# A four-layer mixture-of-experts kernel: the shared expert's first up product moved between the routers' transposes of layers 3 and 4

## The chip, the cores and the metric

The kernel runs on one core of one Trainium2 chip. The metric is the device time of one execution in microseconds (us). Lower is better. The engines are TensorE (PE in the rows; PEld is its weight load), VectorE (DVE), ScalarE (ACT), GpSimd (POOL) and SyncE (SP), which issues most of the DMAs.

## What is computed

The reference is four layers, each `x = x + ffn(cond(x, side, cond))`. `cond` is a scan over time in both directions that gives a factor g, multiplied by sigmoid(x). `ffn` is a mixture of experts over 1024 tokens of width 256. Layers 3 and 4, which the change touches, read (cut):

```python
# layer 3: E = 16, K = 2, F = 176        layer 4: E = 8, K = 2, I = 512
logits = flat @ gate_w.T                 # router
probs = softmax(logits)
_, top_idx = top_k(logits + expert_bias, K)      # layer 4: top_k(probs), no bias
top_w = probs at top_idx, divided by their sum
for e in range(E):
    out += combine[:, e] * swiglu(flat, w_gate[e], w_up[e], w_down[e])
out += swiglu(flat, sw_gate, sw_up, sw_down)     # the shared expert, every token
```

Layers 1 and 2 have 16 and 8 routed experts with four and two choices for a token and no shared expert.

## The kernel before

The code is written by hand for each engine. Every engine runs its instructions in the order in which they stand, and semaphores tie the engines together. The 1024 tokens are eight tiles of 128 rows, and for the router they go in four parts of two tiles (`PARTS = 4`).

A layer after the first goes like this:

1. *Sum and r.* SP reads the two accumulators of the layer before from DRAM, part by part (L419). VectorE adds them into `x_sb` (`add_up`, L339), ScalarE takes the sigmoid of each part (L843), and VectorE multiplies it with g into `r_sb` (`make_r`, which shows as L1057 `route<-route`).
2. *Router logits.* For each part TensorE transposes r (`transpose_x`, L602: four 128x128 transposes into the part's PSUM bank `xT_ps[h]`), ScalarE copies the bank to SBUF (`copy_xT`, L852), and TensorE multiplies with the router's weights (`logits`, L610). Ahead of the first transposes stand 52 matmuls on constants that no one reads (`keep_busy(52)`, L590, into bank 7), four more ahead of part 1 and two ahead of part 2. Logits of part h - 1 stand behind the transposes of part h. The last logits release VectorE.
3. *Ranking.* VectorE copies the logits (L1221 or L1224), takes the best values and their indices (L1226, L1231), and makes a 0/1 mask (L1238). It then makes the shifted logits (L1057 `gates`), of which ScalarE takes the exponential (L954).
4. *Positions.* TensorE waits for the mask and sums it up into positions and counts (L684 to L688). VectorE turns these into slots and one-hot matrices, and TensorE makes of them the table of tokens for each block (L702). GpSimd gathers the blocks' rows from DRAM (L534).
5. *The shared expert* (layers 3 and 4). It goes over the eight tiles in three lagged steps on TensorE: `shared_up` (L627, gate and up product into `h_ps`), `shared_transpose` (L636) and `shared_down` (L644, into the banks of y). ScalarE applies silu (`shared_function`, L924), copies the up half (L930) and the transposed product (L938), and copies y out (L948). GpSimd multiplies silu and up for the first tiles (L549), VectorE for the later ones. `SHARED_STEPS = {2: (2, 5), 3: (1, 3)}` says which steps stand ahead of the positions, which between the positions and the table of tokens, and which behind.
6. *The blocks.* 124 blocks of 128 rows in all layers, each with its own expert: transpose (L726), up (L745), transpose (L756), down (L768), scaling (L1016), scatter-add to DRAM (L543).

The eight PSUM banks are shared: `lg_ps` is bank 0, `aT_ps` bank 1, `h_ps` banks 2 to 5, `y_ps` banks 6 and 7. The shared expert's up product of layer 3 goes to bank 2 for tile 0 and bank 3 for tile 1; that of layer 4 fills banks 2 and 3 with each tile. Before, the transposes of parts 2 and 3 stand in banks 2 and 3 too.

In ScalarE's order `shared_function(0)` stands behind the four copies of the transposed parts and ahead of the gates' exponential (L954). Silu, exponential and sigmoid each bring their own table load.

The lines of TensorE's order that the change touches:

```python
for h in range(1, PARTS):
    if h < 3:
        keep_busy([4, 2][h - 1])
    transpose_x(h)
    logits(h - 1)
logits(PARTS - 1).then_inc(s_lg, 1)
```

Behind them stands, in layers 3 and 4, a wait for the shared expert's weights and `shared_steps(l, 0, SHARED_STEPS[l][0], shared)`.

Of the kernel before, what the change touches and what calls it, by code (L numbers as in the profile page):

```python
# [94 lines left out]
def build(nc, x, fsideT, cond, wkv_w, wkv_u, wl, w2tail, gate_w, norm_wc, gate_b, b1, b2, router_scale, expert_scale, expert_bias, out):  # L95
    ctx = ExitStack()
    with ctx:
# [3 lines left out]
        def sem(name):  # L101
            return ctx.enter_context(nc.semaphore(name))
# [21 lines left out]
        W2_LOADED, W3_LOADED = 16 * (1 + L[2].slots), 32 * (L[3].slots - LATE)  # L124
# [89 lines left out]

        ps = [ctx.enter_context(nc.psum_tensor(f"ps{n}", [P, 512], F32)) for n in range(8)]
        tT_ps, aT_ps, h_ps, y_ps = ps[0], ps[1], ps[2:6], ps[6:8]
        xT_ps = [ps[1], ps[4], ps[2], ps[3]]
        g_ps = ps[5]
        lg_ps, pos_ps, map_ps = ps[0], ps[5], ps[0]
        count_ps = pos_ps[:, NT * 16:NT * 16 + 16]  # L220
# [8 lines left out]
        s_w = [sem(f"weights{l}_loaded") for l in range(LAYERS)]  # L229
# [31 lines left out]
        s_early = sem("weights3_partly_loaded")  # L261
# [42 lines left out]
        SHARED_STEPS = {2: (2, 5), 3: (1, 3)}  # L304
# [4 lines left out]
        def act_made(l, j):  # L309

            m = SHARED_STEPS[l][1]
            earlier = [SHARED_STEPS[k][1] for k in SHARED_STEPS if k < l]
            return (s_sham, sum(earlier) + j + 1) if j < m else (s_shav, sum(NT - k for k in earlier) + j - m + 1)

        def shared_steps(l, lo, hi, parts):
            for n in range(lo, hi):
                for lag, part in enumerate(parts):
                    if 0 <= n - lag < NT:
                        part(n - lag)
# [12 lines left out]
        def xT_tile(c, j):  # L332
            tiles = NT // PARTS
            return xT[:, j // tiles, c, j % tiles * P:(j % tiles + 1) * P]
# [234 lines left out]
        def _(pe):  # L569
            pe.wait_ge(s_const, 12)  # L570

            def transpose_pair(q):
                bank = ps[2 + q.p % 2] if q.l == 0 else g_ps
                pe.wait_ge(s_g, q.n + 1)
                if q.n >= 2:
                    pe.wait_ge(s_gst, q.n - 1 if q.l == 0 else q.n)
                for i in range(2):
                    for j in range(2):
                        mm = pe.transpose(bank[:, (2 * i + j) * P:(2 * i + j + 1) * P], nd[q.l][q.p][:, 0, i, :].rearrange("p (t s) -> p s t", s=2)[:, j, :], ident[:, :])  # L579
                mm.then_inc(s_gtr, 1)  # L580

            def keep_warm(n):

                for _ in range(n):
                    pe.matmul(y_ps[1][:, 0:2 * P], iota2[:, 0:P // 2, :].rearrange("p s w -> p (s w)"), iota2[:, :, :].rearrange("p s w -> p (s w)"), start=True, stop=True)

            def keep_busy(n):

                for _ in range(n):
                    pe.matmul(y_ps[1][:, 0:512], ones[:, :], bias_hi[:, 0:512], start=True, stop=True)  # L590

            for l, ly in enumerate(L):
                F, E, K, H = ly.first, ly.E, ly.K, ly.H

                def transpose_x(h):

                    pe.wait_ge(*((s_gst, h // 2 * 2 + 2) if l == 0 else (s_xin, PARTS * l + h + 1)))
                    tiles = NT // PARTS
                    for c in range(C):
                        for j in range(tiles):  # L600
                            at = (c * tiles + j) * P
                            mm = pe.transpose(xT_ps[h][:, at:at + P], r_sb[:, h * tiles + j, c * P:(c + 1) * P], ident[:, :])  # L602
                    mm.then_inc(s_xtr, 1)

                def logits(h):

                    pe.wait_ge(s_xTa, PARTS * l + h + 1)
                    for j in range(h * NT // PARTS, (h + 1) * NT // PARTS):
                        for c in range(C):
                            mm = pe.matmul(lg_ps[:, j * E:(j + 1) * E], xT_tile(c, j), gw[l][:, c, :], start=(c == 0), stop=(c == C - 1))  # L610
                    return mm
# [6 lines left out]
                def shared_up(j):  # L618
                    apart = 1 if ly.up > 512 else 2
                    if j >= apart:  # L620

                        pe.wait_ge(*((s_shf, base + j + 1 - apart) if j - apart < SHARED_STEPS[l][1] else act_made(l, j - apart)))
                    cols = [(0, ly.up)] if ly.up <= 512 else [(0, 512), (512, 512)]
                    for n, (o, w) in enumerate(cols):
                        to = h_ps[j % 2 if len(cols) == 1 else n]
                        for c in range(C):
                            mm = pe.matmul(to[:, 0:w], xT_tile(c, j), W[l][:, E, w1_at(c) + o:w1_at(c) + o + w],  # L627
                                           start=(c == 0), stop=(c == C - 1))
                    mm.then_inc(s_shh, 1)
# [18 lines left out]
                shared = [shared_up, shared_transpose, shared_down]  # L648

                if l == 0:  # L650
                    for p in range(3):
                        transpose_pair(Pair(0, p))
                    transpose_x(0)
                    transpose_x(1)
                    keep_warm(12)
                    transpose_pair(Pair(0, 3))
                    pe.wait_ge(s_const_dve, 1)
                    logits(0)
                    logits(1)
                    transpose_x(2)  # L660
                    transpose_x(3)
                    logits(2)
                    logits(3).then_inc(s_lg, 1)
                else:
                    pe.wait_ge(s_y, F)
                    keep_busy(52)
                    pe.wait_ge(s_gst, PAIRS_PER_LAYER * (l + 1))
                    if l == 1:
                        pe.wait_ge(s_const_dve, 2)
                    transpose_x(0)  # L670
                    for h in range(1, PARTS):
                        if h < 3:
                            keep_busy([4, 2][h - 1])
                        transpose_x(h)
                        logits(h - 1)
                    logits(PARTS - 1).then_inc(s_lg, 1)
                if ly.shared:
                    pe.wait_ge(*((s_w[2], W2_LOADED) if l == 2 else (s_early, W3_LOADED)))
                    shared_steps(l, 0, SHARED_STEPS[l][0], shared)

                if l == 1:
                    keep_busy(5)
# [115 lines left out]
        def _(sc):  # L798
# [99 lines left out]
            for l, ly in enumerate(L):  # L898
# [33 lines left out]
                def shared_copy(j):  # L932
                    a = j % 2
                    sc.wait_ge(s_shtr, base + j + 1)
                    if j >= 2:
                        sc.wait_ge(s_shmm, base + j - 1)
                    full = len([w for _, w in ly.chunks if w == P])
                    mark = sc.activation(aT[:, a, 0:full, :].rearrange("p j n -> p (j n)"), aT_ps[:, 0:full * P], ACT.Copy)  # L938
                    for n, (_, w) in enumerate(ly.chunks):
                        if w < P:  # L940
                            mark = sc.activation(aT[0:w, a, n, :], aT_ps[0:w, n * P:(n + 1) * P], ACT.Copy)
                    mark.then_inc(s_shaT, 1)
# [48 lines left out]
                def copy_act(r):  # L991

                    g = F + r
                    sc.wait_ge(s_atr, g + 1)
                    if g >= 2:
                        sc.wait_ge(s_ymm, g - 1)
                    full = len([w for _, w in ly.chunks if w == P])
                    mark = sc.activation(aT[:, g % 2, 0:full, :].rearrange("p j n -> p (j n)"), aT_ps[:, 0:full * P], ACT.Copy)
                    for j, (_, w) in enumerate(ly.chunks):
                        if w < P:  # L1000
                            mark = sc.activation(aT[0:w, g % 2, j, :], aT_ps[0:w, j * P:(j + 1) * P], ACT.Copy)
                    mark.then_inc(s_aT, 1)
# [415 lines left out]
```

## Time and profile before

| | |
|---|---|
| runs of the kernel before | 756.35 us median of 3 (749.79 to 757.75) |
| the profiled execution's own time | 758.38 us |
| its span, first to last instruction | 756.6 us |
| TensorE busy | 638.5 us, 84% of the span |
| VectorE, ScalarE, GpSimd busy | 388.1, 315.1, 350.2 us |
| mean granted TensorE clock | 0.955 of full speed |

The span leaves out 1.8 us that the execution's own time holds. Rows of the timeline give the start in us from the span's start, the duration, the engine, the line, the operation with what it writes and reads, how many instructions were merged, and in brackets how long the engine sat idle ahead of it and what ended that. A TensorE product of two float32 operands is listed as two matmuls. The ends of matmuls are modelled, so the start of the next row says more than a row's own duration.

### The profile page before, as it was taken

To read this page: it belongs to the slowest core of one execution; us is meant where nothing else is said; L and a number is where in the kernel's file an instruction comes from. 1 tells how busy PE (TensorE), PEld (TensorE's weight loads), DVE (VectorE), ACT (ScalarE), POOL (GpSimd) and SP (SyncE) were. 2 spreads that over 40 slices of the span, in tenths; PEclk is the share of its full clock that TensorE was granted. 3 is DMA by queue.
4 is the path that set the end of the run, shared out by engine and by line. 5 is a ranking of instruction groups with operands and counts; after the bars stand their busy time and mean duration, and the time that the engine had idled before them with its cause. 6 is when DMAs were issued, how large, how long until landed. Compare 5 with 4: busy or idle time off the path is not lost.

```text
span 756.6 us, 11008 instructions
## 1 busy us (share of the span) xinstructions
PE 638.5 (84%) x2754; PEld 392.0 (52%) x2754; DVE 388.1 (51%) x836; ACT 315.1 (42%) x797; POOL 350.2 (46%) x276
## 2 busy tenths in 40 slices
PE   0047699999999888877898989879989999999990
PEld 0036456666666444544545545545456656666670
DVE  6997678686766165766626264646252122222221
ACT  5676355555545243444425444535352322222220
POOL 2000558888876214776612386766314004444431
PEclk9997999999999989999989997989999999999996
DMA  7996656666655638987353775775693002322226
GB/s 233 432 348 222 222 148 136 151 136 152 136 121 99 155 99 198 285 224 206 51 159 105 232 191 134 176 192 107 173 382 115 28 8 43 50 51 42 36 29 188
DMA packets 65930, 117.24 MB, mean 155 GB/s; under 512 B 13249, under 2 KB 43425, under 8 KB 64721
## 3 DMA queue, kind: packets, MB, share of 16 engines
q1 hardware_dynamic: 42064, 83.18, 32.4%
q0 software_dynamic: 23808, 33.35, 25.2%
q8 instruction: 29, 0.48, 0.2%
q14 instruction: 29, 0.23, 0.1%
HBM read 80.63 MB, written 35.87 MB: 154 GB/s over the span
## 4 chain that ended last, share of the span: by engine, by line
PE 59%; DMA 13%; DVE 11%; issue 6%; POOL 6%; ACT 2%; SPq 2%; ACTq 0%; POOLq 0%; DVEq 0%
PE ps L745 24%; PE ps L768 12%; DMA xg<-xin_dram,idx_map 6%; PE ps L627 5%; POOL acc_dram L543 4%; DMA acc_dram<-yb,idx_map 3%; PE ps L756 3%; PE ps L590 3%; PE ps L644 3%; PE ps L726 3%; POOL xg L534 3%; DMA route<-acc_dram 2%; DMA route<-exp_dram 2%; DVE arena L1057 2%; PE ps L610 2%
## 5 line engine op out<-in xcount | busy, mean ns | idle before, releaser
L543 POOL DMA_INDIRECT acc_dram<-yb,idx_map x124 | 202.0, 1629 | 196.8 <-ACT yb L1016 154.0
L745 PE MATMUL ps<-arena,tT 128*128 x588 | 265.0, 581 | 0.6 <-ACT tT L974 0.6
L534 POOL DMA_INDIRECT xg<-xin_dram,idx_map x124 | 133.5, 1077 | 65.4 <-issue 34.7
L768 PE MATMUL ps<-arena,aT 128*128 (+1 forms) x588 | 156.3, 390 | 0.2 <-issue 0.2
L745 PEld LDWEIGHTS ps<-arena,tT 128*128 128x128 f32 x588 | 108.6, 195 | 79.2 <-issue 70.8
L988 ACT ACTIVATE s<-ps 128x256 f32<-128x256 f32 (+2 forms) x124 | 50.4, 407 | 151.9 <-PE ps L745 151.2
L768 PEld LDWEIGHTS ps<-arena,aT 128*128 128x128 f32 (+1 forms) x588 | 101.1, 193 | 19.5 <-issue 11.2
L1016 ACT ACTIVATE yb<-ps,xg 128x256 f32<-128x256 f32 x124 | 58.8, 475 | 104.7 <-PE ps L768 99.3
L1057 DVE TENSOR_TENSOR act<-s,ps 128x176 f32<-128x176 f32 (+2 forms) x85 | 39.8, 468 | 113.3 <-ACT s L988 69.0
L726 PE MATMUL ps<-ident,xg 128*128 128x128 f32 x248 | 50.3, 285 | 30.5 <-DMA xg<-xin_dram,idx_map 22.4
L756 PEld LDWEIGHTS ps<-ident,act 128*128 128x128 f32 (+1 forms) x294 | 39.2, 139 | 57.0 <-issue 53.3
L1351 DVE COPY aT<-ps 128x512 f32<-128x512 f32 x23 | 15.9, 691 | 93.9 <-PE ps L756 93.9
L726 PEld LDWEIGHTS ps<-ident,xg 128*128 128x128 f32 x248 | 31.7, 143 | 54.5 <-DMA xg<-xin_dram,idx_map 25.4
L590 PE MATMUL ps<-bias_hi,ones 128*128 128x512 bf16 x216 | 53.2, 405 | 2.0 <-ACT yb L1016 2.0
L756 PE MATMUL ps<-ident,act 128*128 128x128 f32 (+1 forms) x294 | 53.5, 277 | 0.0
L579 PE MATMUL ps<-ident,arena 128*128 128x128 f32 x16 | 4.5, 436 | 46.6 <-DVE arena L1112 46.6
L974 ACT ACTIVATE tT<-ps 128x256 f32<-128x256 f32 x77 | 29.1, 378 | 35.0 <-PE ps L726 34.6
L627 PE MATMUL ps<-arena,route 128*128 128x512 f32 (+1 forms) x96 | 42.1, 578 | 1.5 <-ACT act L930 1.5
L1057 DVE TENSOR_TENSOR route<-route 128x512 f32<-128x512 f32 (+1 forms) x48 | 38.5, 823 | 7.3 <-ACT route L843 6.7
L1105 DVE RECIPROCAL route<-route 128x256 f32<-128x256 f32 x24 | 41.8, 1743 | 0.1
L1339 DVE TENSOR_SCALAR act<-ps 128x256 f32<-128x256 f32 x47 | 19.9, 423 | 39.6 <-ACT s L988 39.5
L339 DVE TENSOR_TENSOR x_sb<-x_sb,route 128x512 f32<-128x512 f32 x16 | 10.9, 689 | 55.8 <-DMA route<-acc_dram 55.6
(171 smaller groups left out, 711.6 us busy)
## 6 DMA issues: line engine op xcount, KB each, us to landing
arena<-in_w SPq DMA_DIRECT2D x18, 768.0 KB, 7.5
arena<-in_w SPq DMA_DIRECT2D x4, 3072.0 KB, 22.1
arena<-in_w SPq DMA_DIRECT2D x17, 480.0 KB, 7.0
route<-exp_dram SPq DMA_DIRECT2D x24, 256.0 KB, 4.4
arena<-in_w SPq DMA_DIRECT2D x1, 6144.0 KB, 20.4
exp_dram<-arena SPq DMA_DIRECT2D x4, 1024.0 KB, 5.0
xin_dram<-route SPq DMA_DIRECT2D x16, 256.0 KB, 3.5
acc_dram<-x_sb SPq DMA_DIRECT2D x4, 1024.0 KB, 5.0
```

The source lines that it names most:

```text
L534: pool.indirect_dma_start(out=xg[:, q, 0:ly.row], out_offset=None, in_=xin_dram[l], in_offset=bass.IndirectOffsetOnAxis(ap=idx_map[:, r:r ...
L543: pool.indirect_dma_start(out=acc_dram[l][q], out_offset=bass.IndirectOffsetOnAxis(ap=idx_map[:, r:r + 1].bitcast(U32), axis=0), in_=yb[:, ...
L590: pe.matmul(y_ps[1][:, 0:512], ones[:, :], bias_hi[:, 0:512], start=True, stop=True)
L627: mm = pe.matmul(to[:, 0:w], xT_tile(c, j), W[l][:, E, w1_at(c) + o:w1_at(c) + o + w], start=(c == 0), stop=(c == C - 1))
L726: mm = pe.transpose(tT_ps[:, c * P:(c + 1) * P], xg[:, g % RING, c * P:(c + 1) * P], ident[:, :])
L745: mm = pe.matmul(to[:, 0:w], tT[:, g % 2, c, :], W[l][:, bass.ds(e, 1), w1_at(c) + o:w1_at(c) + o + w].rearrange("p o n -> p (o n)"), star ...
L756: mm = pe.transpose(aT_ps[0:w, j * P:(j + 1) * P], act[:, g % 2, o:o + w], ident[:, :])
L768: mm = pe.matmul(y_ps[g % 2][:, 0:D], aT[0:w, g % 2, j, :], W[l][0:w, bass.ds(e, 1), w2_at(j):w2_at(j) + D].rearrange("p o n -> p (o n)"), ...
L988: sc.activation(s1[:, at:at + H], h_ps[h_bank(l, g)[0]][:, 0:H], [ACT.Sigmoid, ACT.Gelu, ACT.Silu, ACT.Silu][l], scale=(1.702 if l == 0 el ...
L1016: sc.activation(yb[:, g % YRING, :], y_ps[g % 2][:, 0:D], ACT.Copy, scale=xg[:, g % RING, bass.ds(e + D, 1)]).then_inc(s_y, 1)
L1057: return ve.tensor_tensor(o, a, b, op)
L1105: mark = tick(ve.reciprocal(n_d[:, 1, k - 6, :], n_d[:, 1, k - 6, :]))
```

## The change

In layers 3 and 4 the shared expert's up product of tile 0, with its wait for the weights, moves to just behind the logits of part 0, ahead of the transposes of part 2. The two constant matmuls that stood there stay in layer 2 alone. The shared expert's steps behind the logits begin at 1. In all layers the transposes of parts 2 and 3 go to banks 6 and 7 in place of 2 and 3. Nothing else changes on any engine; behind the place of the change the line numbers are higher by two.

```diff
-        xT_ps = [ps[1], ps[4], ps[2], ps[3]]
+        xT_ps = [ps[1], ps[4], ps[6], ps[7]]
...
                     for h in range(1, PARTS):
-                        if h < 3:
+                        if h == 1 or l == 1 and h == 2:
                             keep_busy([4, 2][h - 1])
                         transpose_x(h)
                         logits(h - 1)
+                        if ly.shared and h == 1:
+                            pe.wait_ge(*((s_w[2], W2_LOADED) if l == 2 else (s_early, W3_LOADED)))
+                            shared_up(0)
                     logits(PARTS - 1).then_inc(s_lg, 1)
                 if ly.shared:
-                    pe.wait_ge(*((s_w[2], W2_LOADED) if l == 2 else (s_early, W3_LOADED)))
-                    shared_steps(l, 0, SHARED_STEPS[l][0], shared)
+                    shared_steps(l, 1, SHARED_STEPS[l][0], shared)
```

TensorE in layer 3 before, from the transposes of part 1 on (bank numbers are those of PSUM; `gw2` are the router's weights, `arena` the experts'):

```order
L602 MATMUL ps4<-ident,route 128x128 x4
L610 MATMUL ps0<-gw2,route 128x16 x4
L590 MATMUL ps7<-bias_hi,ones 128x512 x2
L602 MATMUL ps2<-ident,route 128x128 x4
L610 MATMUL ps0<-gw2,route 128x16 x4
L602 MATMUL ps3<-ident,route 128x128 x4
L610 MATMUL ps0<-gw2,route 128x16 x8
L627 MATMUL ps2<-arena,route 128x352 x2
L627 MATMUL ps3<-arena,route 128x352 x2
```

The same place in the changed kernel:

```order
L602 MATMUL ps4<-ident,route 128x128 x4
L610 MATMUL ps0<-gw2,route 128x16 x4
L627 MATMUL ps2<-arena,route 128x352 x2
L602 MATMUL ps6<-ident,route 128x128 x4
L610 MATMUL ps0<-gw2,route 128x16 x4
L602 MATMUL ps7<-ident,route 128x128 x4
L610 MATMUL ps0<-gw2,route 128x16 x8
L627 MATMUL ps3<-arena,route 128x352 x2
```

The up product of tile 0 takes the place of the two constant matmuls, and that of tile 1 stays behind the last logits.

TensorE in layer 4 before, from the logits of part 0 to the first matmul on the mask:

```order
L610 MATMUL ps0<-gw3,route 128x8 x4
L590 MATMUL ps7<-bias_hi,ones 128x512 x2
L602 MATMUL ps2<-ident,route 128x128 x4
L610 MATMUL ps0<-gw3,route 128x8 x4
L602 MATMUL ps3<-ident,route 128x128 x4
L610 MATMUL ps0<-gw3,route 128x8 x8
L627 MATMUL ps2<-arena,route 128x512 x2
L627 MATMUL ps3<-arena,route 128x512 x2
L684 MATMUL ps5<-mask,before 128x64
```

The same place in the changed kernel:

```order
L610 MATMUL ps0<-gw3,route 128x8 x4
L627 MATMUL ps2<-arena,route 128x512 x2
L627 MATMUL ps3<-arena,route 128x512 x2
L602 MATMUL ps6<-ident,route 128x128 x4
L610 MATMUL ps0<-gw3,route 128x8 x4
L602 MATMUL ps7<-ident,route 128x128 x4
L610 MATMUL ps0<-gw3,route 128x8 x8
L686 MATMUL ps5<-mask,before 128x64
```

Here nothing is left between the last logits and the matmuls on the mask.

## Rows read from the trace of the kernel before

**Rows 1.** Busy time of each engine by stretch, columns as in the first row.

```profile
core 0: us, PE busy (x) PEld busy (x) DVE busy (x) ACT busy (x) POOL busy (x), PEclk, DMA share, GB/s
380.00:400.00 20.00, 19.97 (x107) 11.68 (x108) 5.38 (x9) 7.12 (x10) 1.55 (x1) 0.89 0.59 185
...
572.00:602.00 30.00, 30.00 (x115) 18.93 (x113) 5.02 (x11) 8.04 (x17) 7.72 (x8) 1.00 0.21 63
```

**Rows 2.** TensorE's timeline in layer 3, from the two constant matmuls on.

```profile
395.88 0.59 PE L590 MATMUL ps<-bias_hi,ones 128*128 128x512 bf16 x2
396.31 0.60 PE L602 MATMUL ps<-ident,route 128*128 128x128 f32 x4
...
398.03 1.92 PE L610 MATMUL ps<-gw,route 128*128 128x16 f32 x16
399.79 2.61 PE L627 MATMUL ps<-arena,route 128*128 128x352 f32 x8
...
403.48 0.23 PE L684 MATMUL ps<-mask,before 128*128 128x128 bf16 x1 [0.56 <-DVE mask L1238]
...
406.80 0.44 PE L636 MATMUL ps<-ident,act 128*128 128x128 f32 x2 [1.40 <-POOL act L549]
```

**Rows 3.** The chain that ended last, in layer 3 (start, us, what).

```profile
403.64 0.30 DVE gates L1057
...
404.30 1.28 ACT L924
...
406.20 0.56 POOL act L549
```

**Rows 4.** TensorE's timeline in layer 4, from the two constant matmuls on.

```profile
550.11 0.59 PE L590 MATMUL ps<-bias_hi,ones 128*128 128x512 bf16 x2
550.84 0.66 PE L602 MATMUL ps<-ident,route 128*128 128x128 f32 x4
...
552.62 1.91 PE L610 MATMUL ps<-gw,route 128*128 128x8 f32 x16
554.39 5.38 PE L627 MATMUL ps<-arena,route 128*128 128x512 f32 x8
559.60 0.19 PE L684 MATMUL ps<-mask,before 128*128 128x64 bf16 x1
...
560.94 3.70 PE L627 MATMUL ps<-arena,route 128*128 128x512 f32 x8 [0.79 <-ACT act L930]
564.47 0.60 PE L636 MATMUL ps<-ident,act 128*128 128x128 f32 x4
```

**Rows 5.** VectorE's timeline in layer 4.

```profile
554.57 0.23 DVE L1224 COPY xg<-ps 128x64 f32<-128x64 f32 x1 [2.82 <-PE ps L610]
...
557.06 0.29 DVE L1238 TENSOR_REDUCE mask<-xg 128x64 bf16<-128x128 f32 x1
...
562.48 0.23 DVE L1057 TENSOR_TENSOR gates<-gates,mask 128x64 f32<-128x64 f32 x1 [5.01 <-ACT gates L954]
```

**Rows 6.** ScalarE's timeline in layer 4.

```profile
559.80 0.60 ACT L924 ACTIVATE s<-ps 128x512 f32<-128x512 f32 x1 [5.08 <-PE ps L627]
560.29 0.59 ACT L930 ACTIVATE act<-ps 128x512 f32<-128x512 f32 x1
```

**Rows 7.** Busy time by stretch in layer 4, columns as in rows 1.

```profile
552.00:554.00 2.00, 2.00 (x20) 2.00 (x19) 0.00 (x0) 1.29 (x3) 0.00 (x0) 1.00 1.23 516
...
554.95:558.30 3.35, 3.35 (x6) 1.29 (x5) 2.42 (x27) 0.00 (x0) 0.00 (x0) 0.50 1.09 470
```

**Rows 8.** Layer 2: TensorE's timeline behind the last logits.

```profile
269.67 1.24 PE L590 MATMUL ps<-bias_hi,ones 128*128 128x512 bf16 x5
272.75 0.23 PE L684 MATMUL ps<-mask,before 128*128 128x64 bf16 x1 [1.84 <-DVE mask L1238]
```

**Rows 9.** Layer 2: busy time by stretch, columns as in rows 1.

```profile
267.90:271.60 3.70, 3.01 (x23) 2.15 (x21) 1.68 (x21) 3.47 (x10) 0.55 (x1) 1.00 1.01 367
271.70:278.40 6.70, 5.65 (x29) 2.35 (x30) 5.46 (x32) 1.74 (x3) 1.02 (x1) 0.50 0.01 2
```

## The prediction

> **What bounds the kernel now.** I read the busy time by stretch first, to see which engine fills the two routers that the change touches. In layer 3 TensorE is busy for 19.97 of the 20 us from 380 to 400, and behind layer 4's router, from 572 to 602, for 30.00 of 30 [rows 1]. The reader is to see that TensorE, not VectorE, carries both stretches: where TensorE has no gap, an instruction put into it moves all that is behind it.
>
> Then TensorE's timeline around the place. In layer 3 the two constant matmuls that go take 396.31 - 395.88 = 0.43 us, and the transposes behind them carry no idle mark: part 2 was there already, so there is no gap to fill but these 0.43 us [rows 2]. Behind the logits stand the up products of tiles 0 and 1, then a wait of 0.56 for the mask, and later one of 1.40 for GpSimd's product [rows 2]. The chain of waits says what that second wait hangs on: VectorE's shifted logits, ScalarE's exponential, a table load of 1.28, silu, GpSimd [rows 3]. It begins at the last logits.
>
> In layer 4 the slot is 550.84 - 550.11 = 0.73 us [rows 4]. There the up product of tile 0 stands between the logits and the matmuls on the mask. It takes 559.60 - 554.39 = 5.21 us, though the same product of tile 1 takes 564.47 - 560.94 = 3.53 [rows 4]. VectorE has the mask at 557.06 + 0.29 = 557.35, so TensorE comes to it 2.25 late, and VectorE then sits idle for 5.01 for the gates' exponential, which stands behind the silu of tile 0 in ScalarE's order [rows 5, 6]. That wait is what the change can remove. But from 572 on TensorE alone is the bound [rows 1], so what VectorE gains there counts only as far as TensorE starts tile 1 sooner.
>
> Last the granted clock, the reason for 5.21 in place of 3.53: it is at 2.4 GHz (1.00) from 552 to 554, and at 1.2 (0.50) from 554.95 to 558.30 [rows 7]. TensorE had been busy for the whole of 552 to 554, with the narrow logits. In layer 2, after the same logits, 1.24 of wide constant matmuls and a wait of 1.84 [rows 8], it fell too: 1.00 from 267.90 to 271.60, 0.50 from 271.70 to 278.40 [rows 9].
>
> **The change part by part.** *Banks 6 and 7 for the transposes of parts 2 and 3.* No wait is added. The constant matmuls in bank 7 are TensorE's own and stand ahead, and the first down product comes after the copies. Cost 0, in all four layers.
>
> *The wait for the weights.* It now stands ahead of part 2's transposes, and all of the router is queued behind it. Before, the up products ran without a wait [rows 2, 4], so the weights were there by 399.79 and 554.39. The bound is the move itself: at most 3.9 us in layer 3 and 4.3 in layer 4. I take 0, as nothing marks a late load.
>
> *Layer 3.* The product of tile 0 takes 2.61 / 2 = 1.30 us [rows 2] and replaces 0.43. The last logits, the mask, the shifted logits and GpSimd's product all end 1.30 - 0.43 = 0.87 later. What it leaves behind the logits only widens TensorE's wait for the mask: the removed 1.30 is cover, not path. The transposes of tile 1's product at 406.80 start at 407.67, and all behind them moves with them. If part 2 came late by as much as in layer 4, the slot would be 0.73 and the cost 0.57, the lower end. The clock can add to it: behind the logits there is now 1.30 of wide work in place of 2.61 ahead of a longer wait, which is nearer to layer 2's picture [rows 8] than to the one before. A fall doubles tile 2's up product, 1.30 more, of which the wait of 1.40 hides nearly all. I take 0.3 for the rest, an estimate, between 0 and the 5.21 - 3.53 = 1.7 that the fall in layer 4 cost. Layer 3: +1.2, from 0.6 to 2.6.
>
> *Layer 4.* The product takes 3.53 at 2.4 GHz and replaces a slot of 0.73, so the last logits come 2.80 later, and VectorE has the mask at 557.35 + 2.80 = 560.15. ScalarE meanwhile does its table load of 1.28 [rows 3], silu 0.60 and copy 0.59 [rows 6], together 2.47, behind the copy of part 3, which ends ahead of the last logits at 554.4 + 2.80 = 557.2. It is through by 559.7, so tile 1's up product no longer waits for it. TensorE is empty from 557.2 to 560.15. The matmuls on the mask took 560.94 - 0.79 - 559.60 = 0.55 [rows 4], so tile 1's product starts at 560.70, against 560.94: a gain of 0.24, all that is left of VectorE's 5.01.
>
> Against it stands the clock. The narrow logits with nothing wide behind them and then 2.9 us of nothing are a poorer stretch than either of the two that it fell after [rows 7, 8]. I expect it at 1.2 GHz when the mask comes. The low stretch costs at least nothing and at most a doubling of the mask's matmuls and tile 1's product, 0.55 + 3.53 = 4.1. I take the fall's own row in this layer, 1.7, and 0.3 for the mask's matmuls, an estimate (half of 0.55). Layer 4: -0.24 + 2.0 = +1.8, from -0.2 to +3.9.
>
> On the clock the Trainium skill (TensorE: Matmul & The Clock Gate, "Part 1: The HAM clock gate") says that the throttle follows how busy TensorE has recently been, and falls back after idleness. Rows 7 differ from a plain reading, as the engine had no idle time from 552 to 554 and the clock fell all the same. By the page alone the narrow logits would be harmless, and only the empty stretch ahead of the mask would decide.
>
> **The sum.** 0.87 + 0.3 - 0.24 + 2.0 = 2.9, or 3.0 with the layers rounded as above. Against the profiled execution's 758.4 (span 756.6 and 1.8 around it) that is 761.4. This execution lies 2.0 above the median of 756.35, so for a median I add the 3.0 there: 759.3, or 0.4% slower. The runs before spread over 8 us (749.8 to 757.8), and 1%, some 7.6 us, is about what a measurement of this kernel can tell from no change. I forecast no change within it.
>
> **The rivals.**
>
> *The clock holds in both routers.* For it: before, layer 3 with 2.61 of wide work behind the logits had no fall that TensorE's rows there show, and where a fall lands has some chance in it. Against: two of the rows' three routers fell. Then 0.87 - 0.24 = +0.6, 757.0.
>
> *VectorE's and ScalarE's chain sets the end of layer 4's router.* For it: the idle time of 5.01 [rows 5] is the longest there. Then the gates' exponential would come behind the shifted logits: mask 560.15, 0.2 for these, 0.36 to the end of the exponential as in layer 3 (404.30 - 403.64 - 0.30) makes 560.7 against 562.48, so -1.8; with layer 3's +1.2 it is -0.6, 755.8. Against: TensorE is full from 572 to 602 [rows 1], so a table of tokens that is ready sooner finds it busy.
>
> *The clock stays low far into the shared expert's loop.* This one ends slower. In layer 2 a low stretch lasted 6.7 us although 5.65 of it were busy [rows 9]. Two such stretches in a row in each of the two layers are 13.4 at half speed; of each, waits hide some 3, so (13.4 - 3) / 2 = 5.2 are lost in each layer: 10.4 + 0.87 - 0.24 = +11.0, 767.4, 1.5% slower. It decides from the point where the first products of the loop fail to bring the clock back. Against: in layer 4 the same product at 1.2 GHz was followed by 2.4 GHz, since tile 1 took only 3.53.
>
> *The move does not take place in time*, since the weights come late: up to 3.9 + 4.3 = 8.2 over the forecast, 767.5. Nothing in the rows speaks for it but that they don't show the landing.
>
> **How the numbers follow.** Forecast, both routers late by some tenths to 3 us: 0.56. Clock holds: 0.22. VectorE's chain: 0.12. Clock low for long: 0.07. Weights late: 0.03. The first three lie between 755.8 and 756.35 + 2.6 + 3.9 = 762.9. The runs' own spread, 6.6 below the median and 1.4 above, widens this for a median of a few runs, by 5 below and 2 above: 751 to 765, which leaves out the last two cases and the ends of the others. Faster by over 1% (under 748.8) needs the spread's lower end and more: 0.04. Slower by over 1% (above 763.9) holds the last two cases: 0.10. The rest, 0.86, is within 1%.
>
> **What would show it.** In layer 3: the last logits end 0.9 later after the 52 constant matmuls' end, TensorE's wait for the mask grows to over 1.5, that for GpSimd's product stays. In layer 4: the slot holds a product of about 3.5, the last logits come 2.8 later, TensorE is empty for some 2.9 ahead of the mask, VectorE's 5.01 falls under 1, and tile 1's product runs at 1.2 GHz for part of its time, longer than 3.53. The prediction is wrong if tile 1's product in layer 4 starts and ends sooner than before, counted from the logits of part 0; if the logits of layer 3 come no later; or if the span changes by more than 8 us.

## The result, and the profile after

| | before | changed |
|---|---|---|
| median of 20 executions each | 754.44 us (748.89 to 762.63) | 757.12 us (751.37 to 768.88) |
| ratio, with its 95% interval | | 1.0069 (1.0046 to 1.0093) |
| profiled execution: span, mean granted clock | 756.6 us, 0.955 | 754.6 us, 0.958 |

The changed kernel is slower by 0.7%, 5.2 us by the ratio (3.5 to 7.0), within the 1% that was forecast. The ratio leaves disturbed executions out, the medians don't; they lie 2.7 apart. The two profiled spans cannot be set against each other: the changed one is 2 us shorter, as parts of the program that are equal in both kernels took other times at another clock. From the first block of layer 2 to the logits of part 0 in layer 3, for one, it is 108.63 us at a mean granted clock of 0.94 before and 103.07 at 0.97 after. So lengths are counted here from the logits of part 0 of a layer (start of the first L610) to the layer's first block (start of its first up product, L745 before, L747 after). Before, that is 29.71 us in layer 3 and 54.81 in layer 4. After, it is 30.55 and 57.15: 0.84 and 2.34 longer, 3.2 together.

Layer 3, TensorE's timeline of the changed kernel (answers to [rows 2]):

```profile
393.00 1.43 PE L627 MATMUL ps<-arena,route 128*128 128x352 f32 x4
394.26 0.60 PE L602 MATMUL ps<-ident,route 128*128 128x128 f32 x4
...
395.98 1.92 PE L610 MATMUL ps<-gw,route 128*128 128x16 f32 x16
397.75 1.43 PE L627 MATMUL ps<-arena,route 128*128 128x352 f32 x4
...
401.44 0.23 PE L686 MATMUL ps<-mask,before 128*128 128x128 bf16 x1 [1.69 <-DVE mask L1240]
...
404.77 0.44 PE L636 MATMUL ps<-ident,act 128*128 128x128 f32 x2 [1.40 <-POOL act L549]
```

The product takes 394.26 - 393.00 = 1.26 in place of the 0.43 in [rows 2]. TensorE's wait for the mask grows from 0.56 to 1.69, and the one for GpSimd's product is 1.40 as it was: what was taken from behind the logits left only a longer wait.

Layer 4, TensorE's timeline (answers to [rows 4]):

```profile
544.77 0.96 PE L610 MATMUL ps<-gw,route 128*128 128x8 f32 x8
545.58 3.68 PE L627 MATMUL ps<-arena,route 128*128 128x512 f32 x8
549.10 0.60 PE L602 MATMUL ps<-ident,route 128*128 128x128 f32 x4
...
550.82 1.91 PE L610 MATMUL ps<-gw,route 128*128 128x8 f32 x16
555.88 0.24 PE L686 MATMUL ps<-mask,before 128*128 128x64 bf16 x1 [3.15 <-DVE mask L1240]
...
556.39 6.05 PE L627 MATMUL ps<-arena,route 128*128 128x512 f32 x8
562.28 0.60 PE L636 MATMUL ps<-ident,act 128*128 128x128 f32 x4
```

VectorE's timeline (answers to [rows 5]), and busy time by stretch, columns as in [rows 1] (answers to [rows 7]):

```profile
552.76 0.23 DVE L1226 COPY xg<-ps 128x64 f32<-128x64 f32 x1 [5.55 <-PE ps L610]
...
554.93 0.57 DVE L1059 TENSOR_TENSOR xg<-xg,iota_row 128x128 f32<-128x128 uint32 x1
555.53 0.29 DVE L1240 TENSOR_REDUCE mask<-xg 128x64 bf16<-128x128 f32 x1
...
556.27 0.23 DVE L1059 TENSOR_TENSOR gates<-gates,mask 128x64 f32<-128x64 f32 x1 [0.32 <-ACT gates L956]
```

```profile
550.00:552.00 2.00, 2.00 (x20) 2.00 (x20) 0.00 (x0) 1.30 (x3) 0.00 (x0) 1.00 0.91 393
552.00:554.00 2.00, 0.72 (x7) 0.63 (x6) 1.17 (x14) 1.99 (x3) 0.00 (x0) 1.00 0.92 393
...
554.40:561.10 6.70, 5.22 (x22) 2.64 (x23) 5.76 (x31) 2.45 (x3) 0.95 (x1) 0.50 0.93 345
```

VectorE's wait of 5.01 is down to 0.32, as the change meant. It buys nothing. Tile 1's up product starts 556.39 - 544.77 = 11.62 after the logits of part 0, against 560.94 - 549.30 = 11.64 before. It then takes 562.28 - 556.39 = 5.89, where it took 3.53 in [rows 4]: TensorE stood empty for 3.15, and the clock was at 1.2 GHz from 554.4 to 561.1. These 54.81 us of before hold a fall of the clock too, over tile 0's product [rows 7]; e8 and e4 below set the two orders against each other without one.

### The profile page after: what moved, and what is told of

The parts are those of the page before. It is cut to its first block, busy times and chain, and to the rows that moved or that the text cites. A ratio compares the mean times of both kernels' runs of the same rounds, so it can differ in the third digit from the quotient of the medians.

```text
span 754.6 us, 11000 instructions
## 1 busy us (share of the span) xinstructions
PE 636.0 (84%) x2750; PEld 391.1 (52%) x2750; DVE 387.7 (51%) x836; ACT 314.6 (42%) x797; POOL 351.5 (47%) x276
## 4 chain that ended last, share of the span: by engine, by line
PE 37%; DMA 10%; POOL 6%; issue 6%; DVE 3%; ACT 1%; SPq 1%; ACTq 0%; POOLq 0%; DVEq 0%
PE ps L747 15%; PE ps L770 7%; PE ps L627 5%; DMA acc_dram<-yb,idx_map 4%; DMA xg<-xin_dram,idx_map 4%; POOL acc_dram L543 4%; PE ps L644 3%; POOL xg L534 2%; PE ps L758 2%; PE ps L590 2%; PE ps L728 2%; DMA route<-acc_dram 1%; PE ps L610 1%; PE ps L636 1%; DMA route<-exp_dram 1%
## 5 line engine op out<-in xcount | busy, mean ns | idle before, releaser
L747 PE MATMUL ps<-arena,tT 128*128 x588 | 264.6, 580 | 0.6 <-ACT tT L976 0.6
L747 PEld LDWEIGHTS ps<-arena,tT 128*128 128x128 f32 x588 | 108.5, 195 | 79.4 <-issue 70.6
L590 PE MATMUL ps<-bias_hi,ones 128*128 128x512 bf16 x212 | 49.3, 389 | 2.0 <-ACT yb L1018 2.0
```

Of the source, the lines that this page charges most:

```text
L747: mm = pe.matmul(to[:, 0:w], tT[:, g % 2, c, :], W[l][:, bass.ds(e, 1), w1_at(c) + o:w1_at(c) + o + w].rearrange("p o n -> p (o n)"), star ...
```

## The experiments

The theory: the moved product delays everything behind it in layer 3 by the difference of 1.30 and 0.43, and in layer 4 it costs the clock. The rivals: the other banks cost something; layer 3 carries the larger part; the narrow logits and not the empty time bring the clock's fall.

The table holds the profiles, one execution each, in us: from the logits of part 0 to the first block in layers 3 and 4, and the up products of tiles 0 and 1 in layer 4 (start to the next row's start), of which 3.5 is 2.4 GHz throughout.

| profile | layer 3 | layer 4 | tile 0, tile 1 |
|---|---|---|---|
| before | 29.71 | 54.81 | 5.21, 3.53 |
| before again (e8) | 29.72 | 53.06 | 3.52, 3.53 |
| banks alone (e1) | 29.72 | 54.77 | 5.21, 3.54 |
| move in layer 3 alone (e2) | 30.69 | 58.38 | 5.59, 3.54 |
| changed | 30.55 | 57.15 | 3.52, 5.89 |
| changed again (e7) | 30.70 | 56.99 | 3.52, 5.73 |
| move in layer 4 alone (e3) | 29.77 | 56.29 | 3.51, 5.01 |
| changed, filler in layer 4 (e4) | 30.72 | 54.69 | 3.52, 3.51 |
| the same again (e10) | 32.20 | 54.69 | 3.51, 3.52 |
| second up product in the gap (e5) | 30.00 | 56.78 | 3.52, 6.44 |
| and silu ahead of exp in layer 3 (e6) | 28.10 | 55.45 | 3.5, 5.11 |
| the same again (e12) | 28.10 | 55.59 | 3.5, 5.23 |
| and filler in the gap (e9) | 29.55 | 53.89 | 3.51, 3.54 |
| silu ahead of exp in layer 3 alone (e11) | 28.54 | 55.26 | 5.22, 3.54 |

In the expectations of e5, e7, e8 and e10, the transposes of tile 1 in layer 4 are those of tile 0, which stand behind tile 1's up product. Line numbers differ from run to run by the lines that an edit adds.

**e1, the banks alone.**

```diff
-        xT_ps = [ps[1], ps[4], ps[2], ps[3]]
+        xT_ps = [ps[1], ps[4], ps[6], ps[7]]
```

> The kernel before with only the banks of parts 2 and 3 changed (6 and 7 in place of 2 and 3). My theory, that the time goes into TensorE's order: no wait is added, so the ratio to before is 1.000 within 0.003, and from the logits of part 0 to the first block's up product of layers 3 and 4 the lengths are those of before (29.7 and 54.8 us) but for the clock. Rival, that the other banks cost something of their own: 1.002 to 1.004, in which case up to 2 of the changed kernel's 5 us (0.69%) are not the move's.

Ratio 1.0004 (0.9949 to 1.0059). The interval is too wide to say much; the profile is plainer: 29.72 and 54.77, the lengths of before to 0.04. The banks cost nothing that the trace shows.

**e2 and e3, one layer each** (`MOVED` stands for 2 in e2 and 3 in e3, layers counted from 0; banks 6 and 7 in both). The edit is shown against the kernel before, and shortened; in the moved layer the steps behind the logits begin at 1.

```diff
-                        if h < 3:
+                        if h == 1 or l != MOVED and h == 2:
                             keep_busy([4, 2][h - 1])
                         transpose_x(h)
                         logits(h - 1)
+                        if l == MOVED and h == 1:
+                            pe.wait_ge(...)
+                            shared_up(0)
```

> The move in layer 3 alone, layer 4 in the order of before (banks 6 and 7 for all). Theory: 1.30 replaces 0.43, ratio 1.001 (0.9 us), and up to 1.0025 if the clock falls there in some executions. In the profile the logits of part 0 to the first block's up product take 0.85 longer than the 29.7 of before. Rival, that layer 3 carries the larger part (the clock falls behind its logits in most executions): 1.004 or more, and tile 1's or 2's up product longer than 1.30 in the profile.

> The move in layer 4 alone, layer 3 in the order of before. Theory: nothing is gained by VectorE's shorter wait, and the up product of tile 1 runs at 1.2 GHz, so the ratio is 1.003 (2.3 us), and from the logits of part 0 to the first block's up product 57.1 in place of 54.8. It can be 1.005 where before is spared its own fall in some executions, as then 3.5 to 4 us stand against it. Rival, that VectorE's chain counts: 0.998.

Ratios 1.0012 (0.9976 to 1.0048) and 1.0019 (0.9976 to 1.0062). The intervals still hold the rivals' 1.004 and 0.998, so it is the profiles that decide. Each layer's length moves where the move is: 30.69 in e2, 56.29 in e3 with 29.77 in its layer 3. So layer 3 is not the larger part. VectorE's chain does not count in e3: the matmul for the table of tokens comes 23.69 after the logits of part 0, against 22.21 before.

The sign of the rival in e2 did show, though. Behind layer 3's logits the clock fell, with TensorE busy for 10.55 of the 10.60 us ahead of it, and tile 2's up product took 403.82 - 401.22 = 2.60:

```profile
396.80 2.21 PE L627 MATMUL ps<-arena,route 128*128 128x352 f32 x4
...
401.22 2.69 PE L627 MATMUL ps<-arena,route 128*128 128x352 f32 x4
403.82 0.57 PE L636 MATMUL ps<-ident,act 128*128 128x128 f32 x2
```

```profile
387.00:397.60 10.60, 10.55 (x70) 8.00 (x70) 4.56 (x9) 5.79 (x10) 0.00 (x0) 0.99 0.67 243
397.70:403.90 6.20, 5.15 (x26) 2.58 (x25) 5.41 (x37) 3.70 (x7) 1.10 (x2) 0.50 0.06 22
```

It cost almost nothing. The wait of 1.40 for GpSimd's product is gone there, and the transposes of tile 1 come 403.82 - 391.24 = 12.58 after the logits of part 0, as in the changed kernel's first profile (404.77 - 392.19), where layer 3 had no fall. The same fall stands in layer 3 of e4 and e7: 12.58 in both, 30.72 and 30.70 for the layer against 30.55 without the fall.

e2's layer 4, in the order of before, took 58.38, more than the changed kernel's 57.15. Its rows, TensorE's timeline and busy time by stretch:

```profile
546.09 0.59 PE L590 MATMUL ps<-bias_hi,ones 128*128 128x512 bf16 x2
547.17 0.85 PE L602 MATMUL ps<-ident,route 128*128 128x128 f32 x4 [0.49 <-DVE route L1061]
...
550.26 3.42 PE L610 MATMUL ps<-gw,route 128*128 128x8 f32 x16
553.54 5.76 PE L627 MATMUL ps<-arena,route 128*128 128x512 f32 x8
559.13 0.19 PE L688 MATMUL ps<-mask,before 128*128 128x64 bf16 x1
```

```profile
547.80:557.70 9.90, 9.90 (x35) 7.56 (x34) 2.87 (x29) 2.48 (x3) 0.00 (x0) 0.50 1.02 432
```

The clock was at 1.2 GHz from 547.8 to 557.7, through the logits and into the up product. In e1 it fell as in the profile of before, and in e8, below, not at all: three pictures of one order.

**e8 and e7, before and changed again.**

> The kernel before unaltered, one look, for a second sample of where the clock falls in its layer 4. Logits of part 0 to tile 1's transposes: 15.2 as in two profiles so far, 18.7 as in the third, or 13.4 if the clock holds there (15.2 less 1.7).

> The changed kernel unaltered, for a second sample of where the clock falls. By the sum of the two layers apart (1.0012 and 1.0019) its ratio is 1.003; by the first measurement 1.007. In the profile layer 3 again takes 0.85 longer from the logits of part 0 to tile 1's transposes, and layer 4 1 to 3.5 longer than the 15.2 of before, by where the clock falls.

TensorE's timeline of e8 in layer 4:

```profile
547.24 0.96 PE L610 MATMUL ps<-gw,route 128*128 128x8 f32 x8
...
552.27 3.68 PE L627 MATMUL ps<-arena,route 128*128 128x512 f32 x8
555.79 0.19 PE L684 MATMUL ps<-mask,before 128*128 128x64 bf16 x1
...
557.13 3.70 PE L627 MATMUL ps<-arena,route 128*128 128x512 f32 x8 [0.79 <-ACT act L930]
560.66 0.60 PE L636 MATMUL ps<-ident,act 128*128 128x128 f32 x4
```

The clock held through all of layer 4, from the logits of part 0 to the first block:

```profile
547.24:600.30 53.06, 51.44 (x238) 33.03 (x237) 15.71 (x66) 20.16 (x36) 11.52 (x11) 1.00 0.50 182
```

Both products take 3.5, and the transposes come 560.66 - 547.24 = 13.42 after the logits of part 0, as the third of the expected values said. Layer 4 of before thus takes 53.06, 54.8 or 58.4, by where the clock falls and, in e2 and e11, by part 2, which came 0.4 to 0.5 later. The mean of the five profiles with that order of layer 4 (54.81, 53.06, 54.77, 58.38 and 55.26) is 55.3. In the changed order the clock fell in all three profiles (57.15, 56.99, 56.29, mean 56.8) and was low over tile 1's product. e7's ratio is 1.0053 (1.0018 to 1.0088).

**e4 and e10, the empty time filled.** The changed kernel and, behind the last logits of layer 4:

```diff
+                if l == 3:
+                    keep_busy(13)
```

> The changed kernel with 13 constant matmuls (2.8 us at 2.4 GHz) behind the last logits of layer 4, in the empty time ahead of the mask. Theory, that the emptiness lets the clock fall: it stays at 2.4 GHz, tile 1's up product takes 3.5 in place of 5.9, and the time is 2 us under the changed kernel's, ratio to before 1.002 to 1.004. Rival, that the narrow logits alone bring the fall (as before, where it fell with TensorE busy throughout): the clock falls all the same, the filler takes twice as long and delays the mask's matmuls, and the ratio is 1.007 to 1.009.

> The changed kernel with 13 constant matmuls behind the last logits of layer 4, a second time. If filling the empty time is what holds the clock, tile 1's up product takes 3.5 again and the transposes behind it come 15.05 after the logits of part 0, against 16.6 to 17.5 in three profiles without the filler. If the first one was luck of where the clock's falls land, it is 16.5 or more this time. Ratio to before 1.002 to 1.004 in the first case.

TensorE's timeline of e4, and its busy time over layer 4:

```profile
545.96 0.96 PE L610 MATMUL ps<-gw,route 128*128 128x8 f32 x8
...
557.08 0.20 PE L688 MATMUL ps<-mask,before 128*128 128x64 bf16 x1 [0.34 <-DVE mask L1242]
...
557.50 3.68 PE L627 MATMUL ps<-arena,route 128*128 128x512 f32 x8
561.01 0.60 PE L636 MATMUL ps<-ident,act 128*128 128x128 f32 x4
```

```profile
545.96:600.65 54.69, 53.54 (x248) 34.05 (x248) 16.25 (x66) 20.15 (x36) 11.96 (x11) 1.00 0.48 177
```

The clock stays at 2.4 GHz in both profiles, tile 1's product takes 3.51 and 3.52, and layer 4 takes 54.69 twice, 2.5 under the changed kernel's. So wide work behind the same logits held the clock, in two profiles of two against none of three without it. The empty time alone did not bring the falls, though. In e3, one of the three, the clock was down as the logits ended, before the empty time had begun:

```profile
553.80:553.90 0.10, 0.07 (x1) 0.00 (x0) 0.00 (x0) 0.10 (x1) 0.00 (x0) 0.50 1.14 492
```

And in the order of before, with the up product right behind the logits, it fell in four profiles of five. What tells these cases apart stays open.

e4 and e8 both have the clock at 1.00 throughout, so they show what the order alone costs in layer 4: 54.69 - 53.06 = 1.63. Tile 1's product starts 557.50 - 545.96 = 11.54 after the logits of part 0, against 557.13 - 547.24 = 9.89, since 3.53 us went into a slot of 0.73 and no other useful work stands between the logits and the mask.

The ratios, 1.0041 (0.9995 to 1.0087) and 1.0029 (0.9984 to 1.0075), lie under the changed kernel's as expected, but their intervals overlap it. In e10 layer 3 took 1.5 longer than in the four other profiles with the moved product (32.20 against 30.55 to 30.72): there the clock fell later, in the shared expert's loop, where no wait hid it:

```profile
405.00:407.00 2.00, 2.00 (x6) 0.95 (x4) 1.09 (x4) 0.86 (x4) 0.51 (x1) 0.50 0.53 98
```

**e5, e6 and e12, useful work in the gap.** Layer 3's order on TensorE as before in all three. e5 is e3 with the up product of tile 1, and the transposes of tile 0 behind it, ahead of the mask in layer 4:

```diff
-        SHARED_STEPS = {2: (2, 5), 3: (1, 3)}
+        SHARED_STEPS = {2: (2, 5), 3: (2, 3)}
```

> Layer 3 in the order of before. In layer 4 the moved up product of tile 0 as in the changed kernel, and the up product and transposes of tile 1 also ahead of the matmuls on the mask, in the 3.15 us in which TensorE is empty. Theory, that the moved product only loses since the time it sets free behind the logits stays empty: tile 1's up product starts about 9.3 after the logits of part 0, when ScalarE has copied tile 0's up half, TensorE is no longer empty long enough to lose its clock, and the matmul for the table of tokens comes at 19.7 after these logits, against 22.2 before and 24.6 in the changed kernel. Ratio to before 0.9965 (2.5 us). Rival, that the late mask holds up VectorE and by it the table of tokens: TensorE waits there, comes no sooner than 22, and the ratio is 1.000 or more.

TensorE's timeline of e5:

```profile
552.21 6.60 PE L627 MATMUL ps<-arena,route 128*128 128x512 f32 x8 [1.34 <-ACT act L934]
558.65 0.60 PE L636 MATMUL ps<-ident,act 128*128 128x128 f32 x4
...
566.35 0.36 PE L706 MATMUL ps<-xg,route 128*128 128x24 f16 x8 [0.49 <-DVE xg L1061]
```

The product starts 552.21 - 542.92 = 9.29 after the logits of part 0, as said, but the clock fell in the 1.34 of emptiness ahead of it (granted 0.64 in the mean from 550.9 to 552.2, and 0.50 from 551.3 to 558.0): it took 6.44, and the table of tokens came at 23.43, not 19.7, TensorE waiting for VectorE there as the rival had it. Ratio 0.9991 (0.9953 to 1.0030): no gain.

e6 and e12 are e5 with ScalarE's order changed in layer 3:

```diff
+                ahead_of_exp = 2 if l == 2 else 1
                 if ly.shared:
-                    shared_steps(l, 0, 1, shared)
+                    shared_steps(l, 0, ahead_of_exp, shared)
                 sc.wait_ge(s_shift, l + 1)
...
-                    shared_steps(l, 1, NT + 1, shared)
+                    shared_steps(l, ahead_of_exp, NT + 1, shared)
```

> The kernel of the run before this one, and in layer 3 (order of TensorE as before) ScalarE takes silu and copies of tile 1 and the transposed tile 0 ahead of the gates' exponential. Theory, that the wait of 1.40 for GpSimd's product in layer 3 comes from the exponential's place in ScalarE's order: the transposes of tile 1 start 10.3 after the logits of part 0, not 11.7, and the ratio to before is 0.9945 to 0.995 (4 us). Rival, that the later exponential (about 0.7) delays the mask's chain on VectorE and takes the gain back: 11.7 stays for the table of tokens' matmul less than 0.5 sooner, 0.9965.

> The kernel with silu ahead of the exponential in layer 3 and tile 1's up product ahead of the mask in layer 4, a second time. If it is faster than before, its ratio is again 0.995 to 0.998. If the first one was luck of where the clock falls, it is 0.999 or more; layer 4 takes 55 to 57 from the logits of part 0 to the first block's up product, no better than the 53 to 58 of before, and only layer 3's 28.1 is a gain that stays.

In layer 3 the transposes of tile 1 came 10.18 after the logits of part 0 in both, where they came at 11.73 before, and the layer's length fell by 1.6 to 28.10 in both. The ratios are 0.9962 (0.9930 to 0.9994) and then 0.9998 (0.9966 to 1.0030): the second run did not repeat the first, so this pair does not show a kernel faster than before. Both times its ratio lies under the changed kernel's.

**e11, ScalarE's order in layer 3 alone**, on the kernel before.

> The kernel before with one edit: in layer 3 ScalarE takes silu and copies of tile 1 and the transposed tile 0 ahead of the gates' exponential. Theory: the wait of 1.40 for GpSimd's product goes, from the logits of part 0 to the first block's up product of layer 3 it takes 28.1 in place of 29.7, and the ratio is 0.998 (1.6 us), about what this measurement can just tell. Rival: the ratio of 0.9962 with layer 4's change came from this edit alone by something behind the router, then it is 0.996.

Ratio 0.9973 (0.9930 to 1.0017), on the expected side and not apart from 1; the rival's 0.996 lies within it too. Layer 3 took 28.54, not 28.1: part 2 came late in the profiled execution, so that the slot of 0.43 was 0.80.

**e9, the gap of e6 filled** with six constant matmuls behind the last logits of layer 4.

> The kernel with silu ahead of the exponential in layer 3 and tile 1's up product ahead of the mask in layer 4, and six constant matmuls (1.3 us) in layer 4 behind the last logits, in the wait for ScalarE's copy in which the clock fell without them. Theory: the clock holds, tile 1's up product takes 3.5 in place of 6.4, the matmul for the table of tokens comes about 20 after the logits of part 0 (22.1 without the filler), and the ratio to before is 0.992 to 0.994. Rival, that the narrow logits are enough for the fall: the product still takes 5 to 6.5, and the ratio stays at 0.996.

TensorE's timeline of e9:

```profile
547.96 1.46 PE L590 MATMUL ps<-bias_hi,ones 128*128 128x512 bf16 x6
549.44 3.70 PE L627 MATMUL ps<-arena,route 128*128 128x512 f32 x8
552.98 0.60 PE L636 MATMUL ps<-ident,act 128*128 128x128 f32 x4
```

The clock held, the product took 3.54, and the table of tokens came at 20.54, the expected place. Layer 4 took 53.89, under all other profiles but e8's. Yet the ratio is 0.9996 (0.9961 to 1.0032), far from the 0.992 to 0.994 that I expected, though the medians lie 3.7 us apart (750.03 and 753.73). Whether it is faster than before is open. In its profile layer 3 gave most of the gain of e6 back, 29.55 in place of 28.10. The clock fell there too, over the first two up products, which took 4.14 in place of 2.68:

```profile
397.00:400.00 3.00, 3.00 (x6) 1.68 (x6) 2.86 (x28) 0.53 (x2) 0.12 (x1) 0.50 0.55 204
```

## Why the prediction came out as it did

The forecast was +3.0 us and the profile shows +3.2; the ratio says 5.2 (3.5 to 7.0), so as a whole it was under the measured size. That the profile comes so near is in part luck: four terms of the sum missed by 0.2 to 0.7, and nearly cancel. The measurement was also finer than the prediction took it to be: it tells these 0.7% from no change. Step by step:

*Banks and the wait for weights, 0 each.* Right: e1's lengths are those of before, and the moved product starts without an idle mark in both layers.

*Layer 3, +0.87 for the displacement.* Right: 0.84 in the profile without a fall. *The 0.3 for the clock* stood for a mean over cases, and the case that it was worked out from came: in e2, e4 and e7 tile 2's up product took 2.60, twice 1.30, and the wait for GpSimd's product hid it, all but 0.15. In the first profile there was no fall, in e10 a later one of 1.5. The mean of the five with the moved product (30.55, 30.69, 30.70, 30.72, 32.20) is 30.97, against 29.78 of five with the order of before, among them 30.00 with a fall (e5): +1.2, as the sum had it.

*Layer 4, -0.24 for the earlier start.* Wrong, it is -0.02. The mask was ready 555.82 - 544.77 = 11.05 after the logits of part 0, where the sum has 10.85. One of VectorE's operations ahead of it took 0.57 in place of 0.29 (see the last section), and the logits came 0.08 sooner than worked out. The sum also went by a start of tile 1's product that the fall of before had made late: against e8, without a fall, the moved order starts it 1.65 later (e4), and a sum made against that one profile cannot show this. *The 0.3 for slower matmuls on the mask.* Wrong too, they took 556.39 - 555.88 = 0.51, and 0.42 in e4 at the higher clock.

*The clock's fall over tile 1's product, +1.7.* The fall came, but its size was too small: 5.89 - 3.53 = 2.36 here, and 5.73 and 5.01 in two other profiles. The row that I took it from was a fall of 3.35 us [rows 7]; this one lasted 6.7. Against the profile of before, whose own fall cost 1.7, the fall is all of layer 4's loss: with the clock held, e4 is at 54.69, 0.1 under it. Against e8 it is 2.5 of 4.1, and the order's 1.63 is the rest.

*What the sum was made against.* One profile of before, with a fall in it. Against e8 the change costs 3.9 to 4.1 in layer 4; against e2's, it gains. Means of five and three profiles give 56.8 - 55.3 = 1.5, with layer 3's 1.2 makes 2.7. Two halves apart measured 0.9 and 1.4 us, 2.3 together, and both intervals hold 0. The ratios of the whole, 5.2 and 4.0 (1.4 to 6.7), are above that. Whether the difference is more frequent falls of the clock than these profiles caught, or something behind the routers, stays open. For the second there is no sign: from the first block of layer 4 to the end the fourteen profiles take 152.2 to 153.3 us in either order, and from that of layer 3 to layer 4's logits of part 0 they take 116.5 to 124.5, with means of 120.2 where layer 3's product is moved and 120.7 where it is not. These 8 us lie in a part that the change leaves as it was, and the single executions of a kernel spread by as much and more.

*The rivals.* "The clock holds" was met in layer 3's router in two profiles of five with the moved product there, and in layer 4's in none of three without a filler. Its price of +0.6 was right against the profile of before (54.69 against 54.81 in layer 4); with the clock held on both sides the traces make it 0.84 + 1.63 = 2.5. "VectorE's chain sets the end" is out: its 5.01 went and the table of tokens came 24.55 after the logits of part 0, not 22.21. "Low far into the loop" was not met in layer 4, where the clock was back at 561.1, within tile 1's product; nearest to it is e10's layer 3.

*The narrow logits and the clock.* The prediction weighed the narrow logits of [rows 7], over which the clock fell with TensorE busy, against an empty stretch. The runs speak for both. With wide work in layer 4's empty stretch the clock held (1.00 in e4 and e10). But in e3 it fell before that stretch, in layer 3 of e2 after 10.55 busy us of 10.60, and in layer 4 of e2, where it fell behind a wait of 0.49, it stayed at 1.2 GHz through 9.90 busy us of 9.90, most of it narrow logits and an up product. By the rule of the Trainium skill (TensorE: Matmul & The Clock Gate, "Part 1: The HAM clock gate") activity of TensorE keeps the clock up. The traces agree for e4 and e10; in e2 and e3 the busy share of the rows does not tell when it falls.

## What to carry to other kernels

Filling a gap with useful work pays only if the gap is as long as the work; here 1.30 went into 0.43 and 3.53 into 0.73, and what was set free stood ahead of a wait that something else ended. A profile to compare with can hold a fall of the clock of its own, which hides what a new order costs; a second one shows it. Before an instruction is moved away, ask what the engine does in its old place: if the answer is nothing, the granted clock belongs in the sum, for the work that comes next. Where single profiles of one program differ by more than the change, compare stretches between two fixed instructions over several profiles.

## What the runs showed of the hardware that I had not expected

Two of VectorE's operations with two operands from SBUF took longer while GpSimd's product ran. In the changed kernel that product of layer 4 ran here:

```profile
554.10 1.26 POOL L549 TENSOR_TENSOR act<-act,s 128x512 f32<-128x512 f32 x1 [19.74 <-ACT act L932]
```

Within it VectorE's comparison of indices (554.93, shown above) took 0.57 and ended at 555.50, just behind the product's end at 555.36. The same operation took 0.29 before, when GpSimd was idle:

```profile
556.73 0.29 DVE L1057 TENSOR_TENSOR xg<-xg,iota_row 128x128 f32<-128x128 uint32 x1
```

Before, the product of tile 1 lay beside another one, a product of 64 elements in a row, which took 1.23 there and ended at 567.18, just behind 567.11:

```profile
565.84 1.27 POOL L549 TENSOR_TENSOR act<-act,s 128x512 f32<-128x512 f32 x1 [3.61 <-ACT act L930]
565.95 1.23 DVE L1057 TENSOR_TENSOR gates<-gates,small 128x64 f32<-128x64 f32 x1
```

After the change GpSimd was idle there, and it took 0.23 (start 559.91). The Trainium skill (SBUF — State Buffer, "Who interferes with whom") has the rule: a VectorE instruction with two SBUF inputs contends with a GpSimd instruction that reads SBUF. The traces agree, 0.57 against 0.29 and 1.23 against 0.23; the forecast left it out.

The clock's falls are not tied to the program alone: layer 4 in the order of before, the same instructions but for two banks, was at 2.4 GHz throughout in one profile (53.06), lost 1.7 over tile 0's product in three (54.81, 54.77, 55.26), and about 5 in a fifth (58.38), where part 2 was also 0.4 late.
